# A sorted-edge graph kernel: four column-to-row turns of the set-up go through TensorE instead of through memory

**Profile.** How to read it: one execution, slowest core, us unless ns; L and a number is a source line. 1 busy time by engine, 2 the same in 40 slices (tenths; PEclk the granted TensorE clock), 3 DMA queues, 4 the chain that set the end, 5 groups by cost and what they waited for, 6 DMA issues and landing times.

```text
span 3294.6 us, 78637 instructions
## 1 busy us (share of the span) xinstructions
PE 3081.2 (94%) x23962; PEld 2977.4 (90%) x23963; DVE 2553.0 (77%) x8033; ACT 1722.4 (52%) x3532; POOL 2071.5 (63%) x2361
## 2 busy tenths in 40 slices
PE   0999999999997999999999971999999999999998
PEld 0999999999997999999999971899999899999997
DVE  5888778888874999999999986677776676766765
ACT  1888888888884666666666640232222232222222
POOL 3555566555554565555666521788887787777774
PEclk9999999999998999999999985999999999999999
DMA  3666666666665888888888860212222222222110
GB/s 104 166 181 184 184 183 185 185 185 185 184 171 157 238 238 235 236 234 238 236 238 239 238 162 12 42 41 43 45 42 43 43 51 50 45 47 48 42 39 15
DMA packets 471219, 447.55 MB, mean 136 GB/s; under 512 B 171791, under 2 KB 426262, under 8 KB 471169
## 3 DMA queue, kind: packets, MB, share of 16 engines
q1 hardware_dynamic: 342721, 259.26, 28.0%
q0 software_dynamic: 126048, 184.62, 22.9%
q10 hardware_dynamic: 2400, 3.15, 0.3%
HBM read 317.89 MB, written 130.78 MB: 136 GB/s over the span
## 4 chain that ended last, share of the span: by engine, by line
PE 77%; POOL 9%; issue 7%; DVE 4%; DMA 2%; ACT 0%; SPq 0%; POOLq 0%; DVEq 0%; ACTq 0%
PE ps L1279 15%; PE ps L1277 15%; PE ps L1278 15%; PE ps L1291 14%; PE ps L1284 6%; PE ps L1430 3%; PE ps L1429 3%; PE ps L1431 3%; POOL sb_X L385 3%; PE ps L1298 3%; POOL sb_SG L385 2%; POOL result L464 2%; POOL rest_rows L471 1%; DVE sb_G L934 1%; DVE sb_U L1027 1%
## 5 line engine op out<-in xcount | busy, mean ns | idle before, releaser
L661 DVE TENSOR_TENSOR sb_U<-ps,sb_U 128x500 fp32r<-128x500 f32 x800 | 502.7, 670 | 170.0 <-ACT sb_U L1100 168.4
L385 POOL DMA_INDIRECT sb_GB<-hidden,sb_idx x500 | 517.9, 1036 | 176.2 <-issue 176.2
L385 POOL DMA_INDIRECT sb_G<-in_x,sb_idx x500 | 513.5, 1027 | 176.1 <-issue 175.5
L1100 ACT ACTIVATE sb_U<-ps 128x500 fp32r<-128x500 f32 x800 | 437.3, 587 | 283.2 <-PE ps L1291 210.2
L1250 ACT ACTIVATE sb_GL<-ps,sb_fb_col 128x500 f32<-128x500 f32 x416 | 282.0, 678 | 431.6 <-PE ps L1431 398.5
L1291 PE MATMUL ps<-sb_S,sb_GB 128*128 128x100 f32 x4000 | 481.2, 276 | 27.5 <-ACT sb_GB L1119 19.5
L1291 PEld LDWEIGHTS ps<-sb_S,sb_GB 128*128 128x128 f32 x4000 | 468.7, 194 | 28.7 <-issue 17.4
L1277 PE MATMUL ps<-sb_f_hi,sb_U 128*125 128x256 f32 x1664 | 473.3, 284 | 1.8 <-DVE sb_U L1029 1.7
L1278 PE MATMUL ps<-sb_f_lo,sb_U 128*125 128x256 f32 x1664 | 468.2, 281 | 0.0
L1279 PE MATMUL ps<-sb_f_hi,sb_U 128*125 128x256 f32 x1664 | 468.2, 281 | 0.0
L1243 ACT ACTIVATE sb_CTH<-ps 128x500 fp32r<-128x500 f32 x106 | 56.7, 586 | 546.9 <-PE ps L1284 546.9
(11 more groups left out here) (272 smaller groups left out, 8993.0 us busy)
## 6 DMA issues: line engine op xcount, KB each, us to landing
sb_X<-in_x SPq DMA_DIRECT2D x200, 448.0 KB
hidden<-sb_O SPq DMA_DIRECT2D x100, 448.0 KB
sb_XN<-hidden SPq DMA_DIRECT2D x100, 448.0 KB
result<-sb_O SPq DMA_DIRECT2D x100, 448.0 KB
sb_X<-in_x SPq DMA_DIRECT2D x200, 52.0 KB
sb_edge_tab<-edge_records SPq DMA_DIRECT2D x500, 2.0 KB
sb_G<-in_x,sb_idx POOLq DMA_INDIRECT x500
sb_GB<-hidden,sb_idx POOLq DMA_INDIRECT x500
```

The lines of the kernel that those rows point to most:

```text
L385: gp.indirect_dma_start(out=out_t[:, j], out_offset=None, in_=table, in_offset=bass.IndirectOffsetOnAxis(ap=offsets[:, j:j + 1], axis=0), ...
L661: v.tensor_tensor(lo[:, s, d, :], banks[bank][:, 0:GN], hi[:, s, d, :].bitcast(fp32), ALU.subtract).then_inc(e["lo"], 1)
L1100: s_.activation((XTH if own else ATH)[:, s, d, :], banks[bank][:, 0:GN], ACT.Copy).then_inc(e["hi"], 1)
```

**Timings so far.**

| what | value |
|---|---|
| time, median of 3 runs | 3292.69 us (3292.47 to 3295.8) |
| the profiled execution's own time | 3296.34 us, span 3294.6 us |
| TensorE busy over the span | 3081.2 us (94%) |
| chain that ended last, share of TensorE | 77% |
| TensorE busy, 0 to 80 us | 4.95 us |
| TensorE busy, 100 to 200 us | 100.00 us, granted clock 1.00 |
| TensorE busy, 200 to 1000 us | 800.00 us, granted clock 1.00 |
| VectorE busy, 0 to 80 us | 45.43 us |
| first product of a group starts | 76.81 us |
| mean granted clock of the execution | 0.976 |

**Reference program.**

```python
def _mean_aggregate(x, src, tgt, num_nodes):          # 50000 nodes, 50000 edges, D = 256
    summed = segment_sum(x[src], tgt, num_segments=num_nodes)
    count = segment_sum(ones, tgt, num_segments=num_nodes)
    return summed / maximum(count, 1.0)[:, None]

def _sage_conv(x, src, tgt, W_l, b, W_r):
    return _mean_aggregate(x, src, tgt) @ W_l + b + x @ W_r

edges = (src, dst)                                    # sorted by dst
x = x + sage_conv(relu(sage_conv(layernorm(x), edges, W1_l, b1, W1_r)), edges, W2_l, b2, W2_r)
x = x + ffn(layernorm(x))    # 24999 rows with the highest router score go through 256 -> 1024 -> 256
```

**Change tried.** The three tensors in memory for run ends, carries and first edges are gone, and so are the loads of the block neighbours. In their place stand small products on TensorE with the unit matrix (or with one 1.0), whose results VectorE copies out of PSUM. The neighbours come from a unit matrix that is two columns wider, read one column to either side; the row of block ends comes from the diagonal matrix of the ends multiplied by ones. The low parts of the four convolution weights and the biases move behind the records in VectorE's order, and the low part of the first feed-forward weight behind the list of groups. The load of that weight goes to another buffer and is issued at the start; the store of `rest_rows` is issued at the start too. The start of SyncE's record loads still waits for the stores of records and of `rest_rows`, and for `lo_row`.

```diff
@@ -46,9 +46,6 @@
 
     rec = nc.dram_tensor("edge_records", [2 * E + 2 * EC, 4], fp32).ap()
     h_dram = nc.dram_tensor("hidden", [N, D], fp32).ap()
-    ends_dram = nc.dram_tensor("run_ends", [5, R], fp32).ap()
-    carry_dram = nc.dram_tensor("run_carries", [2, R], fp32).ap()
-    lo_dram = nc.dram_tensor("tile_starts", [NT], i32).ap()
     rest_dram = nc.dram_tensor("rest_rows", [(REST_OCTS + 1) * OCT * R, 2], i32).ap()
     stat_dram = nc.dram_tensor("row_stats", [N, 4], fp32).ap()
 
@@ -61,7 +58,8 @@
             return {n: ctx.enter_context(nc.semaphore(prefix + n)) for n in names.split()}
 
 
-        ident, ones = sb("ident", [P, P]), sb("ones", [P, P])
+        ident_w, ones = sb("ident", [P, P + 2]), sb("ones", [P, P])
+        ident = ident_w[:, 1:P + 1]
         ones_r = sb("ones_r", [P, P], f32r)
         iota_n, tile_base = sb("iota_n", [P, GN]), sb("tile_base", [P, NT])
         tri = sb("tri", [R, R])
@@ -91,7 +89,8 @@
 
         X, XN = sb("X", [P, 2, TN, D]), sb("XN", [P, 2, TN, D])
         G, GB = sb("G", [P, 2, TE, D]), sb("GB", [P, 2, TE, D])
-        O = sb("O", [R, 2, TN, D])
+        O128 = sb("O", [P, 2, TN, D])
+        O = O128[0:R]
         S = sb("S", [P, 2, TE, NE])
         idx = sb("idx", [P, 2, TE], u32)
         edge_at = sb("edge_at", [P, 2, TE])
@@ -125,10 +124,10 @@
         run_end = sb("run_end", [R, 5])
         run_row, carry_row, scan_row = sb("run_row", [1, 5, R]), sb("carry_row", [1, 2, R]), sb("scan_row", [1, 2, R])
         carry_in = sb("carry_in", [R, 2])
-        blk_last_i, blk_last = sb("blk_last_i", [1, R], i32), sb("blk_last", [1, R])
-        near_i, near = sb("near_i", [R, 2], i32), sb("near", [R, 2])
+        blk_ends, blk_diag = sb("blk_ends", [R, 2]), sb("blk_diag", [R, R])
+        near = sb("near", [R, 2])
         thr, blk_f, blk_cnt, lo_f = (sb(n, [R, TN]) for n in ("thr", "blk_f", "blk_cnt", "lo_f"))
-        blk_u, lo_i = sb("blk_u", [R, TN], u32), sb("lo_i", [R, TN], i32)
+        blk_u = sb("blk_u", [R, TN], u32)
 
         CH_MAX = -(-E // EC)
         bound, tile_cnt = sb("bound", [1, NT + 1]), sb("tile_cnt", [1, NT])
@@ -152,8 +151,8 @@
         goes_on = XN[0:R].rearrange("p s k d -> p (s k d)")[:, 0:WIDE]
         banks = [ctx.enter_context(nc.psum_tensor(f"ps_{i}", [P, 512], fp32)) for i in range(8)]
 
-        q = sems("q_", "dst_in src_in near_in pool_step pool_const bias_ld w_ld w_hi w_lo ends dram_out ends_in carries "
-                       "rest_set rest_out fix_ok fix_ga place listed carry_ld blk_last_ok blk_all blk_idx row_in lo_done lo_in rec_done rec_out dve_step near_set waited")
+        q = sems("q_", "dst_in src_in near_in pool_step pool_const bias_ld w_ld w_hi w_lo ends ends_in carries "
+                       "rest_set rest_out fix_ok fix_ga place listed carry_ld blk_last_ok blk_all blk_idx row_in lo_done lo_in lo_row rec_done rec_out dve_step waited")
         a = sems("a_", "x0 x1 rec0 rec1 rec2 rec3 st0 st1 ga0 ga1 idx stats aggr sqrt rstd nmr nme xn gn S T A D hi lo h")
         fix_names = "done free rec idx in step aggr sqrt op sums rows row_step row_aggr row_sqrt row_in T lo D res st landed"
         fa, fb = sems("fa_", fix_names), sems("fb_", fix_names)
@@ -188,42 +187,24 @@
         flat = "p k n -> p (k n)"
         weights = [(w, KD, stage[:, n * KD * D:(n + 1) * KD * D], w_hi[c], w_lo[c])
                    for n, (c, w) in enumerate(zip(convs, (W1_l, W1_r, W2_l, W2_r)))]
-        weights += [(F1, KD, stage[:, :], f1_hi, f1_lo), (F2, KH, stage[:, :], f2_hi, f2_lo)]
+        weights += [(F1, KD, O128[:, :, :, :].rearrange("p s k d -> p (s k d)"), f1_hi, f1_lo), (F2, KH, stage[:, :], f2_hi, f2_lo)]
 
         @block.sync
         def _(sp):
 
             sp.dma_start(dst_i, dst_blk).then_inc(q["dst_in"], 16)
             sp.dma_start(src_i, src_blk).then_inc(q["src_in"], 16)
-            sp.wait_ge(q["near_set"], 1)
-            sp.dma_start(near_i[1:R, 0:1], dst_blk[0:R - 1, EB - 1:EB]).then_inc(q["near_in"], 16)
-            sp.dma_start(near_i[0:R - 1, 1:2], dst_blk[1:R, 0:1]).then_inc(q["near_in"], 16)
-            sp.dma_start(blk_last_i[:, :], dst_blk[:, EB - 1:EB].rearrange("p a -> a p")).then_inc(q["near_in"], 16)
-
-            sp.wait_ge(q["ends"], 1)
-            sp.dma_start(ends_dram.rearrange("c p -> p c"), run_end[:, :]).then_inc(q["dram_out"], 16)
-            sp.wait_ge(q["dram_out"], 16)
-            sp.dma_start(run_row[:, :, :], ends_dram[None, :, :]).then_inc(q["ends_in"], 16)
-            sp.wait_ge(q["carries"], 1)
-            sp.dma_start(carry_dram[None, :, :], carry_row[:, :, :]).then_inc(q["dram_out"], 16)
-            sp.wait_ge(q["dram_out"], 32)
-            sp.dma_start(carry_in[:, :], carry_dram.rearrange("c p -> p c")).then_inc(q["carry_ld"], 16)
+            sp.wait_ge(q["rest_set"], 1)
+            sp.dma_start(rest_dram.rearrange("(p a) w -> p (a w)", p=R),
+                         no_row[:, 0:2 * (REST_OCTS + 1) * OCT]).then_inc(q["rest_out"], 16)
 
             sp.wait_ge(q["rec_done"], 1)
             sp.dma_start(rec[0:E, :].rearrange("(p j) w -> p j w", p=R), stat[:, :, :]).then_inc(q["rec_out"], 16)
             sp.dma_start(rec[E:E + EC, :], pad_rec[:, :]).then_inc(q["rec_out"], 16)
 
-            sp.wait_ge(q["rest_set"], 1)
-            sp.dma_start(rest_dram.rearrange("(p a) w -> p (a w)", p=R),
-                         no_row[:, 0:2 * (REST_OCTS + 1) * OCT]).then_inc(q["rest_out"], 16)
-
-            sp.wait_ge(q["lo_done"], 1)
-            sp.dma_start(lo_dram.rearrange("(p k) -> p k", k=TN), lo_i[:, :]).then_inc(q["dram_out"], 16)
-            sp.wait_ge(q["dram_out"], 48)
-            sp.dma_start(lo_row[:, :], lo_dram[None, :]).then_inc(q["lo_in"], 16)
             sp.wait_ge(q["rest_out"], 16)
             sp.wait_ge(q["rec_out"], 32)
-            sp.wait_ge(q["lo_in"], 16)
+            sp.wait_ge(q["lo_row"], 1)
 
 
             def load_x(g, s, first):
@@ -352,11 +333,11 @@
             def iota(t, pattern, base, mult):
                 return gp.iota(t, pattern, base=base, channel_multiplier=mult, allow_small_or_imprecise_dtypes=True)
 
-            gp.memset(ident[:, :], 0.0)
+            gp.memset(ident_w[:, :], 0.0)
             gp.memset(tri[:, :], 1.0).then_inc(q["pool_step"], 1)
             pool.wait_ge(q["pool_step"], 1)
-            gp.affine_select(out=ident[:, :], in_=ident[:, :], compare_op=ALU.not_equal, fill=1.0, base=0,
-                             pattern=[[-1, P]], channel_multiplier=1)
+            gp.affine_select(out=ident_w[:, :], in_=ident_w[:, :], compare_op=ALU.not_equal, fill=1.0, base=1,
+                             pattern=[[-1, P + 2]], channel_multiplier=1)
 
             gp.affine_select(out=tri[:, :], in_=tri[:, :], compare_op=ALU.is_gt, fill=0.0, base=0,
                              pattern=[[1, R]], channel_multiplier=-1)
@@ -542,16 +523,18 @@
             for k in range(TN):
                 v.memset(wg[k].bitcast(i32), N)
             after(v.memset(no_row, N), q["rest_set"])
-            after(v.memset(near_i[:, :], -1), q["near_set"])
             v.memset(pad_rec[:, 1:2], -FAR)
 
             dst_f, one, from_start, to_end, deg = wx[2], wxn[1], wxn[2], wxn[3], wxn[4]
             dve.wait_ge(q["dst_in"], 16)
-            v.tensor_copy(dst_f, dst_i)
-            dve.wait_ge(q["near_in"], 48)
-            v.tensor_copy(blk_last[:, :], blk_last_i[:, :]).then_inc(q["blk_last_ok"], 1)
-            after(v.tensor_copy(near[:, :], near_i[:, :]), st)
+            after(v.tensor_copy(dst_f, dst_i), st)
+            dve.wait_ge(q["pool_const"], 1)
+            v.tensor_scalar(blk_diag[:, :], ident[0:R, 0:R], dst_f[:, EB - 1:EB], None, ALU.mult)
+            after(v.tensor_scalar(blk_ends[:, :], dst_f[:, 0:EB:EB - 1], 1.0, None, ALU.add), q["blk_last_ok"])
             v.tensor_tensor(goes_on[:, 1:EB], dst_f[:, 1:EB], dst_f[:, 0:EB - 1], ALU.is_equal)
+            v.tensor_tensor(wgb[0][:, 1:EB], dst_f[:, 0:EB - 1], dst_f[:, 1:EB], ALU.is_le)
+            dve.wait_ge(q["near_in"], 1)
+            after(v.tensor_scalar(near[:, :], banks[1][0:R, 0:2], -1.0, None, ALU.add), st)
             v.tensor_tensor(goes_on[:, 0:1], dst_f[:, 0:1], near[:, 0:1], ALU.is_equal)
             after(v.tensor_tensor(goes_on[:, EB:EB + 1], dst_f[:, EB - 1:EB], near[:, 1:2], ALU.is_equal), st)
 
@@ -561,40 +544,28 @@
             v.tensor_reduce(run_end[:, 1:2], before, AX.X, ALU.min)
             v.tensor_reduce(run_end[:, 3:4], behind, AX.X, ALU.min)
 
-            v.tensor_tensor(wgb[0][:, 1:EB], dst_f[:, 0:EB - 1], dst_f[:, 1:EB], ALU.is_le)
             after(v.tensor_tensor(wgb[0][:, 0:1], near[:, 0:1], dst_f[:, 0:1], ALU.is_le), st)
             after(v.tensor_reduce(run_end[:, 4:5], wgb[0], AX.X, ALU.min), st)
             v.tensor_copy(run_end[:, 0:1], from_start[:, EB - 1:EB])
             after(v.tensor_copy(run_end[:, 2:3], to_end[:, 0:1]), q["ends"])
 
-            dve.wait_ge(q["pool_const"], 1)
             dve.wait_ge(q["blk_all"], 1)
```

(117 more changed lines are left out.)

**Effect.** The edit saved 0.57% of the run time.

The kernel after takes 3275.5 us (median of 4 runs, 3273.16 to 3277.27) against 3293.31 us before (4 runs): a ratio of 0.9943, interval 0.9928 to 0.9957, or 17.8 us less. The prediction was 3273.5 us with a range of 3269 to 3280.

A forecast was written before the change was run, and what follows sets the result against it. The prediction took the kernel as bound by TensorE from about 100 us on, behind a set-up chain of small VectorE work and DMA round trips. Record loads at about 34 instead of 53.4 us, 19.4 less, gave 3273.5 us, range 3269 to 3280.

The forecast's parts named there:

- the three turns: Set-up chain: round trips of block ends (landed 12.08 us), run ends (out at 17.42), first edges (until 53.41) leave it.
- its last wait: End of set-up: the store of the records, not shortened, becomes the last wait, taken as 10 us, at most 11.1.
- the second scans: Set-up on VectorE: scans that take in the carries start near 17.3 us instead of 33.71.
- the issue of the record store: Set-up, 6.8 us behind the start of the second scans as before: 24 us instead of 40.51.
- the record loads 10 us behind that: SyncE's start after the record store's wait: at about 34 us instead of 53.4, 19.4 us less.
- the run ends ready at 12.7 us: Set-up: with neighbours there about 1.7 us after the targets' cast at 6.70, run ends stand at about 12.7, not 17.42.
- 1.7 us of counts on VectorE: Between run ends and second scans: counts formerly hidden in the DMA wait now add 1.7 us.
- products, copies and scans over the run ends: Between counts and second scans: products, copies and the carry scans take about 3 us.
- biases and weights no longer stand before the second scans: VectorE order in set-up: this move is counted within the second scans' start near 17.3 us instead of 33.71.
- the whole 19.4 us of earlier record loads: From SyncE's record loads onward: everything behind them moves forward by as much, since nothing later depends on wall time.
- the moved work (biases, list and low parts of weights): VectorE behind the set-up chain: some 15 us of work ends near 47 us, before the first gathered rows arrive.
- The other side: TensorE clock stays low longer after the earlier start, mean 0.976 to 0.970: costs 20 us, gives 3293 us; slower 0.02.

**Why the prediction was right.**

**The main cause.** The kernel is bound by TensorE once its group products run, and the set-up is a chain in front of them. Turns from column to row (or back) went through memory in that chain: the block ends (with the neighbours of the blocks), the run ends and the first edges stood in it with their round trips, and that of the carries was covered by 5.1 us of biases and weights. As products with the unit matrix the four turns bring the start of the record loads (SyncE's loads of the stored edge records, which the gathers and products wait for) from 53.5 to 34.2 us, and the time from 3293.3 to 3275.5 us. With all four turns put back through memory and everything else of the change kept, the kernel took 3295.1 us (ratio to before 1.0004, interval 0.9994 to 1.0013): without the products nothing of the gain is left.

**Where it sits.** Put back alone, the neighbours of the blocks delayed the record loads by 7.6 us (3282.4 us), run ends with carries by 9.8 us (3282.9 us), the first edges by 4.3 us (3278.5 us): 21.7 us together, against 20.1 us with all four put back. The prediction held that each of the three turns lies on the chain and that the store of the records becomes its last wait; both were so. SyncE waits 9.1 us for that store in the trace after, and the first edges are ready 1.3 us before it lands.

**The sum.** The prediction put the second scans (those that take in the carries) near 17.3 us (17.67 measured), the issue of the record store at 24 (24.41), the record loads 10 us behind that (9.8) and so at 34 (34.22). The first of these hits is partly luck, as two misses of opposite sign meet in it. The prediction had the run ends ready at 12.7 us and 4.6 us from there to the scans; measured were 11.98 and 5.7. It added 1.7 us of counts on VectorE, which ran beside the products and cost nothing, and took about 3 us for products, copies and scans over the run ends, which took the whole 5.7: five products in a row took 2.25 us, their copies 0.9, the scans over the run ends 1.1, the two products of the carries 1.0.

**The order of the work.** The prediction said that biases and weights no longer stand before the second scans, and counted the head start of the scans as one piece. The runs part it. With turns through memory the new order and the early transfers bring nothing (the 3295.1 us above; the first convolution ends 2.2 us later than before), since the biases and weights (5.1 us) had run while the carries were under way (3.0 us where they stand in the chain), and since the block ends landed 2.9 us later beside the early transfers. With turns as products and the old order the first convolution ends 14.9 us earlier than before (3279.8 us), with both 18.2: the moved work, 5.8 us of VectorE, came into the open only when the wait was gone.

**The step that was off.** The prediction passed the whole 19.4 us of earlier record loads on to the time, and held that the moved work (biases, list and low parts of weights) ends near 47 us, before the first gathered rows arrive. It did end before the first group's gathered rows were all there (48.3 against 52.4 us), but it was not free. The record loads were 19.3 us earlier, the first group product only 18.25 us, and the end of the first convolution 18.24 us. The time, 17.8 us less, is too coarse to show this gap: its interval is 14 to 24 us. Part of the gap is shown: the two subtractions of 2.29 us for the feed-forward weights ran beside the issue of the first gathers, of which two took 2.73 and 2.02 us (one, of 2.39 us, in the kernel before). With those subtractions put behind the first group's statistics every gather took 1.0 us and the first product came 1.4 us sooner after the record loads. The time did not fall (3275.6 us), as the second group then waited instead. The Trainium skill says of this, in "SBUF — State Buffer", Who interferes with whom, that a VectorE instruction with two SBUF inputs contends with a GpSimd instruction that reads SBUF. The trace agrees: the subtraction has two such inputs, and a single-element GpSimd operation of 0.18 us took 2.21 us beside it.

**The other side.** The way to no gain, a longer stretch at the low TensorE clock behind the earlier start, did not come: the granted clock was 0.77 in the 14.9 us from the first group product and 1.00 from there to 100 us, before and after alike; over the execution it was 0.978 (0.976 before).

**Open.** No run changed the record store alone, so how much is left behind it is known only from the trace: 1.3 us until the first edges bind. No run put the early weight load or the early store of `rest_rows` back alone.

**What to carry to other kernels.**

In a set-up that the main stage waits for, a column of 125 numbers that must become a row is cheaper through TensorE and PSUM than through memory when TensorE stands idle: 3.2 us instead of 11.4 us for five columns here. Look first at what the wait had hidden, since work that cost little behind a DMA (5.8 us of biases and weights here) has to be moved out of the chain along with it. A round trip's length in the chain is also not what its removal brings: the next transfer, here a store of 781 KB, may be waiting nearly as long, and of a round trip of 10.1 us only 4.3 were to be had.

**What the runs showed of the hardware that was not expected.**

- Small transfers of single 4-byte elements from partitions to memory were slow for their size: 2.4 KB of run ends took 7.3 to 8.0 us, while a contiguous row of 1 KB took 1.07 to 1.16 us and the load of that row back into columns 1.84 us. The Trainium skill, "DMA: Bandwidth & Descriptors", Specifications, says that transfers under 512 B are read, modified and written; the times go the same way, but no run here separates that cause.
- Transfers on the chain took longer where another ran beside them. In four traces with the load of a 1 MB weight issued 2.9 us behind the 781 KB store of the records, the wait for that store ended 9.65 to 9.95 us after its issue; in the one where the load had ended as the store began, 8.3 us. In the same way the load of the block ends landed at 15.0 to 15.2 us instead of 12.1 beside another weight load and a store of 109 KB. No run changed one of these transfers alone.
